# Graph network on one core: linear share of the scores in the table, slots selected by compares of one tile each

**Trace summary.** The page is one execution under the profiler, slowest core; times in us unless marked ns, Lnnn a source line. Parts: engine busy times, 40 slices in busy tenths (PEclk is TensorE's granted clock), DMA queues, the critical chain, the costliest instruction groups (busy, mean ns, idle before and its releaser), DMA issues. The chain is left out here.

```text
span 7912.9 us, 112109 instructions
## 1 busy us (share of the span) xinstructions
PE 4838.3 (61%) x32954; PEld 3963.3 (50%) x32954; DVE 4476.8 (57%) x15028; ACT 2097.8 (27%) x4735; POOL 5523.4 (70%) x5311
## 2 busy tenths in 40 slices
PE   4799887666666547777656566664555556444442
PEld 3466665566556446666635455553444444333332
DVE  9999998677777653333346666665444443111113
ACT  9454443122222241111121111112232223111110
POOL 0477777577777557777757788774777774777775
PEclk9999999788888755555577766766565558555555
DMA  0122221566666446666557766762555553333333
GB/s 15 32 56 55 53 53 35 157 162 161 158 162 160 107 87 134 134 136 134 127 149 203 205 198 200 207 197 66 156 156 156 156 156 87 99 104 104 105 104 80
DMA packets 1304014, 990.39 MB, mean 125 GB/s; under 512 B 287713, under 2 KB 1192995, under 8 KB 1303411
## 3 DMA queue, kind: packets, MB, share of 16 engines
q0 software_dynamic: 183088, 352.33, 18.0%
q1 hardware_dynamic: 700995, 378.63, 17.1%
q10 hardware_dynamic: 419328, 252.26, 11.6%
HBM read 613.75 MB, written 368.79 MB: 124 GB/s over the span
## 5 line engine op out<-in xcount | busy, mean ns | idle before, releaser
L983 POOL DMA_INDIRECT l_rows<-tab,by_src x1664 | 1813.0, 1090 | 611.0 <-issue 506.6
L983 POOL DMA_INDIRECT l_rows<-tab,by_dst x832 | 974.0, 1171 | 324.8 <-issue 237.2
L983 POOL DMA_INDIRECT l3a_rows<-tab,by_dst x832 | 804.4, 967 | 297.1 <-issue 253.3
L983 POOL DMA_INDIRECT l3b_rows<-tab,by_dst x832 | 793.5, 954 | 294.4 <-issue 253.2
L802 POOL DMA_INDIRECT sorted_dst<-pay,place_i x783 | 792.3, 1012 | 275.3 <-issue 237.8
L1129 PE MATMUL l_ps_z<-l_win,l_sel_t 128*128 128x128 f32 x3328 | 758.0, 355 | 204.6 <-DMA l_rows<-tab,by_dst 178.3
L1430 PE MATMUL l3b_ps_o<-l3b_rows,l3b_sel 128*128 128x128 f32 x1664 | 425.7, 437 | 631.3 <-DMA l3b_rows<-tab,by_dst 631.3
L1129 PEld LDWEIGHTS l_ps_z<-l_win,l_sel_t 128*128 128x128 f32 x3328 | 609.8, 251 | 227.9 <-issue 171.6
L1430 PEld LDWEIGHTS l3b_ps_o<-l3b_rows,l3b_sel 128*128 128x128 f32 x1664 | 370.5, 328 | 686.9 <-issue 686.9
L1430 PE MATMUL l3a_ps_o<-l3a_rows,l3a_sel 128*128 128x128 f32 x1664 | 402.2, 417 | 484.5 <-DMA l3a_rows<-tab,by_dst 484.5
L1457 DVE TENSOR_SCALAR l3b_sel<-iota,by_dst 128x128 f32<-128x128 f16 x832 | 186.1, 303 | 859.3 <-PE l3b_ps_o L1430 855.7
(11 more groups left out here) (423 smaller groups left out, 12349.8 us busy)
## 6 DMA issues: line engine op xcount, KB each, us to landing
parts<-l_sums ACTq DMA_DIRECT2D x416, 264.0 KB
l_win<-win SPq DMA_DIRECT2D x1664, 64.0 KB
parts<-l3a_sums SPq DMA_DIRECT2D x208, 512.0 KB, 3.0
l_row<-slot_rows ACTq DMA_DIRECT2D x624, 128.0 KB, 3.2
parts<-l_sums ACTq DMA_DIRECT2D x208, 272.0 KB, 4.0
parts<-l3b_sums SPq DMA_DIRECT2D x208, 256.0 KB, 2.4
low_bc<-lo_rows SPq DMA_DIRECT2D x194, 256.0 KB
l_rows<-tab,by_src POOLq DMA_INDIRECT x1664
```

What stands on the lines that cost most here:

```text
L983: pool.indirect_dma_start(rows[:, q, g, :], None, table, bass.IndirectOffsetOnAxis(ap=index[:, k * G + g:k * G + g + 1], axis=0))\
```

**Starting point.**

- time, median of 3 runs: 7910.9 us (7909.47 to 7912.47)
- the profiled execution, its span: 7912.9 us
- PE busy: 4838.3 us, 61%
- DVE busy: 4476.8 us, 57%
- ACT busy: 2097.8 us, 27%
- POOL busy: 5523.4 us, 70%

**Computes.**

```python
x_l, x_r = (x @ W_l + b_l), (x @ W_r + b_r)        # per node, 4 heads of 32
e = leaky_relu(x_l[src] + x_r[dst], 0.2)           # per edge, self loops included
logits = einsum('ehc,hc->eh', e, att)              # one score per edge and head
p = exp(logits - segment_max(logits, dst)[dst])
alpha = p / (segment_sum(p, dst)[dst] + 1e-16)
out = segment_sum(x_l[src] * alpha[:, :, None], dst) + bias
x = layernorm(x + elu(layernorm(out) * gamma + beta))
```

**Modification.** In load_step the weights get four more columns between W_l and W_r, each 0.2 times the sum over a head of W_l times the attention vector, and the bias likewise (tile `lean`). The table tab0 then has 132 columns: the gathered features and the linear share of the source's score for each head. In the first attention pass L1161 and L1217 go. L1208 becomes max(z, 0) times 0.8 times the attention vector, written into 32 of 33 columns a head; ACT copies the gathered row's share of the score into the 33rd, and the sum over 33 gives the score. (The target's linear share is the same for all edges of a node and drops out of the softmax.) In both attention passes the compare L1223 becomes four compares, each of one tile's column numbers with a scalar per partition. Setting up, the attention vector is scaled once, and `same` gets a tile of its own.

```diff
-        loads = [(c.w0[:, 0:D], w["L0_gnn_W_l"]), (c.w0[:, D:2 * D], w["L0_gnn_W_r"]),
+        loads = [(c.w0[:, 0:D], w["L0_gnn_W_l"]), (c.w0[:, D + HEADS:], w["L0_gnn_W_r"]),
...
+        tw = 2 * D + HEADS
+        tab = kit.sb("load_tab", [P, 2, CB, tw])
+        bias_bc = kit.sb("load_bias", [P, tw])
+        lean = kit.sb("load_lean", [P, 2, D])
...
-                for table, c0 in ((tab0, 0), (c.win0, D)):
+                for table, c0, c1 in ((tab0, 0, D + HEADS), (c.win0, D + HEADS, tw)):
...
+                        if n == 0:
+                            pe.wait_ge(lean_done, 1)
                         if n == 1:
-                            pe.wait_ge(bias_done, 1)
+                            pe.wait_ge(bias_done, 2)
...
-            act.activation(bias_bc[:], po[1], ACT.Copy).then_inc(bias_done, 1)
+            act.activation(bias_bc[:, 0:D], po[1][:, 0:D], ACT.Copy).then_inc(bias_done, 1)
+            act.activation(bias_bc[:, D + HEADS:], po[1][:, D:2 * D], ACT.Copy).then_inc(bias_done, 1)
...
+            dve.scalar_tensor_tensor(lean[:, 0], c.w0[:, 0:D], LEAK, c.att[:], ALU.mult, ALU.mult).then_inc(leaned, 1)
...
+            dve.tensor_reduce(c.w0[:, D:D + HEADS], lean[:, 0].rearrange("p (h c) -> p h c", h=HEADS), AX.X, ALU.add)\
+               .then_inc(lean_done, 1)
...
+            dve.scalar_tensor_tensor(lean[:, 1], bias_bc[:, 0:D], LEAK, c.att[:], ALU.mult, ALU.mult)\
+               .then_inc(leaned, 1)
+            dve.wait_ge(leaned, 2)
+            dve.tensor_reduce(bias_bc[:, D:D + HEADS], lean[:, 1].rearrange("p (h c) -> p h c", h=HEADS), AX.X,
+                              ALU.add).then_inc(lean_done, 1)
...
-    rw = 2 * D if dot else D
-    v0 = rw - D
+    rw = 2 * D if dot else D + heads
+    v0 = D if dot else 0
+    pw = width if dot else width + 1
...
-        z = kit.sb(f"{name}_z", [P, 2, G * D])
-        prod = kit.sb(f"{name}_prod", [P, 2, G * D])
+        prod = kit.sb(f"{name}_prod", [P, 2, G, heads, pw])
+        att = kit.sb(f"{name}_att", [P, D]) if not dot else None
...
-                if k < GROUPS and not dot:
-                    act.wait_ge(z_done, k + 1)
-                    wait_count(act, prod_done, k - 1)
-                    act.activation(z[:, k % 2], ps_z[k % 2].rearrange("p g d -> p (g d)"), ACT.Relu, scale=1.0 - LEAK)\
-                       .then_inc(relu_done, 1)
+                if 0 <= k - 1 < GROUPS and not dot:
+                    j = k - 1
+                    act.wait_ge(landed[j % RING], landed_before[j % RING] + 16 * G * (j // RING + 1))
+                    if j < 2:
+                        act.wait_ge(bounds, 5)
+                    wait_count(act, score_done, j - 1)
+                    act.activation(prod[:, j % 2, :, :, width], rows[:, j % RING, :, D:], ACT.Copy)\
+                       .then_inc(flat_done, 1)
...
-                        dve.wait_ge(relu_done, j + 1)
-                        of = z[:, j % 2].rearrange("p (g d) -> p g d", g=G)
-                        dve.scalar_tensor_tensor(of, ps_z[j % 2], LEAK, of, ALU.mult, ALU.add).then_inc(leaky_done, 1)
+                        dve.wait_ge(z_done, j + 1)
+                        dve.scalar_tensor_tensor(prod[:, j % 2, :, :, 0:width],
+                                                 ps_z[j % 2].rearrange("p g (h d) -> p g h d", h=heads), 0.0,
+                                                 replicate(att[:].rearrange("p (h d) -> p h d", h=heads), 1, G),
+                                                 ALU.max, ALU.mult).then_inc(prod_done, 1)
...
-                if 0 <= k - 1 < GROUPS and not dot:
-                    j = k - 1
-                    dve.wait_ge(leaky_done, j + 1)
-                    dve.tensor_tensor(prod[:, j % 2].rearrange("p (g d) -> p g d", g=G),
-                                      z[:, j % 2].rearrange("p (g d) -> p g d", g=G),
-                                      replicate(c.att[:], 1, G), ALU.mult).then_inc(prod_done, 1)
...
-                    dve.tensor_tensor(sel[:, j % 3], replicate(c.iota16[:, 0:P], 1, G),
-                                      replicate(slot[:, j * G:j * G + G], 2, P), ALU.is_equal)
+                    for g in range(G):
+                        dve.tensor_single_scalar(sel[:, j % 3, g], c.iota16[:, 0:P],
+                                                 slot[:, j * G + g:j * G + g + 1], ALU.is_equal)
...
                     dve.wait_ge(prod_done, j + 1)
+                    if not dot:
+                        dve.wait_ge(flat_done, j + 1)
...
-    tab0, tab1, tab2 = dram("tab0", (NP, D)), dram("tab1", (NP, D + 4)), dram("tab2", (NP, 2 * D))
+    tab0, tab1, tab2 = dram("tab0", (NP, D + HEADS)), dram("tab1", (NP, D + 4)), dram("tab2", (NP, 2 * D))
```

More of the change, by code:

```diff
@@ L826, in load_step @@
         xt = kit.sb("load_xt", [P, 2, G, P])
-        tab = kit.sb("load_tab", [P, 2, CB, 2 * D])
-        bias_bc = kit.sb("load_bias", [P, 2 * D])
+        tw = 2 * D + HEADS
+        tab = kit.sb("load_tab", [P, 2, CB, tw])
+        bias_bc = kit.sb("load_bias", [P, tw])
+        lean = kit.sb("load_lean", [P, 2, D])
         px = [kit.ps(f"load_px{i}", [P, G, P]) for i in range(2)]
-        po = [kit.ps(f"load_po{i}", [P, 2 * D]) for i in range(2)]
+        po = [kit.ps(f"load_po{i}", [P, tw]) for i in range(2)]
         ps_end = kit.ps("load_ps_end", [NT, 2, P])
@@ L841, in load_step @@
         bias_ps, bias_done = kit.sem("load_bias_ps"), kit.sem("load_bias_done")
+        leaned, lean_done = kit.sem("load_leaned"), kit.sem("load_lean_done")
         stored = [kit.sem(f"load_stored{b}") for b in range(2)]
@@ L869, in _ @@
         def _(pe):
-            pe.matmul(po[1], c.one_rows[:], c.bias_rows[:, 0:2 * D], start=True, stop=True).then_inc(bias_ps, 1)
+            pe.matmul(po[1][:, 0:2 * D], c.one_rows[:], c.bias_rows[:, 0:2 * D], start=True, stop=True)\
+              .then_inc(bias_ps, 1)
             pe.wait_ge(ends, 3)
@@ L950, in _ @@
             dve.reciprocal(c.inv[:], c.inv[:])
-            dve.wait_ge(bias_done, 1)
+            dve.wait_ge(bias_done, 2)
+            dve.scalar_tensor_tensor(lean[:, 1], bias_bc[:, 0:D], LEAK, c.att[:], ALU.mult, ALU.mult)\
[3 more added lines that the diff above has]
+                              ALU.add).then_inc(lean_done, 1)
+            dve.wait_ge(lean_done, 2)
             evict(0)
@@ L1036 @@
 OB = 4
+HEADS = 4
 def attention_pass(nc, c, name, key, heads, dot, table, window_table, runs, slot_rows):
@@ L1069, in attention_pass @@
         sums = kit.sb(f"{name}_sums", [P, OB, G, w])
-        last = prod[0:8].rearrange("p j d -> p (j d)")[:, 0:T]
-        same = z[0:8].rearrange("p j d -> p (j d)")[:, 0:T]
+        last = prod[0:8].rearrange("p j g h d -> p (j g h d)")[:, 0:T]
+        same = kit.sb(f"{name}_same", [8, T])
         ps_z = [kit.ps(f"{name}_ps_z{i}", [P, G, D]) for i in range(2)]
@@ L1124, in _ @@
                     pe.wait_ge(win_in[b], 16 * G * (k // WB + 1))
-                    wait_count(pe, z_free, k - 1)
+                    wait_count(pe, prod_done, k - 1)
                     if not dot:
@@ L1130, in _ @@
                         if not dot:
-                            mm = pe.matmul(ps_z[k % 2][:, g], c.ident[:], rows[:, q, g], start=False, stop=True)
+                            mm = pe.matmul(ps_z[k % 2][:, g], c.ident[:], rows[:, q, g, 0:D], start=False, stop=True)
                     mm.then_inc(z_done, 1)
@@ L1181, in _ @@
         def _(dve):
+            if not dot:
+                dve.tensor_single_scalar(att[:], c.att[:], 1.0 - LEAK, ALU.mult).then_inc(att_done, 1)
             carry_bounds(dve, c, key, last, same, bounds)
             if not dot:
+                dve.wait_ge(att_done, 1)
                 carry_masks(dve, c, key, masks)
@@ L1202, in _ @@
                         dve.wait_ge(landed[j % RING], landed_before[j % RING] + 16 * G * (j // RING + 1))
-                        dve.tensor_tensor(prod[:, j % 2].rearrange("p (g d) -> p g d", g=G), ps_z[j % 2],
+                        dve.tensor_tensor(prod[:, j % 2].rearrange("p g h d -> p g (h d)"), ps_z[j % 2],
                                           rows[:, j % RING, :, 0:D], ALU.mult).then_inc(prod_done, 1)
                     else:
-                        dve.wait_ge(relu_done, j + 1)
-                        of = z[:, j % 2].rearrange("p (g d) -> p g d", g=G)
-                        dve.scalar_tensor_tensor(of, ps_z[j % 2], LEAK, of, ALU.mult, ALU.add).then_inc(leaky_done, 1)
+                        dve.wait_ge(z_done, j + 1)
[3 more added lines that the diff above has]
+                                                 ALU.max, ALU.mult).then_inc(prod_done, 1)
                 if 0 <= k - 2 < GROUPS:
@@ L1233, in _ @@
                     dve.tensor_tensor(val[:, j % 2, :, 0:D].rearrange("p g (h d) -> p g h d", h=heads),
-                                      rows[:, j % RING, :, v0:].rearrange("p g (h d) -> p g h d", h=heads),
```

(6 more changed lines are left out.)

9 lines of the change are left out of this document (4 added, 5 removed).

**Effect.** The kernel now needs 1.8% less time.

The changed kernel takes 7764.5 us in the median (7758.5 to 7773.1, 4 runs) against 7910.2 for the kernel before in the same comparison: a ratio of 0.9818, 95% interval 0.9807 to 0.9830, 146 us less. I had said 7650 us, 256 less. The direction and the place were right, the size was not.

The account below looks back on a forecast made before the run. POOL alone was taken to bound both attention passes. Second pass -146, first pass -112, load step +2 gave -256 us off 7910.9: 7655, stated as 7650 us; 8-in-10 range 7545 to 7765.

Parts of the forecast that it names:

- the excess over 5.02 us a group: Attention passes: time beyond four undisturbed gathers with issue, put down to DVE's holds; 0.88 and 1.04 us per group, 399 us.
- The price of the holds that remain: Both attention passes after: L1212, L1229 with L1233, and L1190 cost 0.45, scaled 0.34 us per group; period 5.36 us.
- A compare of one tile holds too briefly to matter and lets POOL in between.: Four new compares in both attention passes: no hold of their own taken; bounds 0 and 0.8 us of hold.
- What L1217 is worth is its hold: First attention pass: removing L1217 removes its hold in front of L1223, leaving 0.34 us per group; pass gains 112 us.
- ACT's new order: First attention pass: ACT's queue released a group earlier, shortening the lag, not POOL's train; worth 0, up to 16 us.
- The second pass's phase estimate: Second attention pass: from timeline phases, delays settle near half the overlap; 0.1 to 0.45 us per group, containing 0.34.
- DMA and PE carry the faster passes: Attention passes: DMA share rises from 0.70 to 0.79 in the second; PE's clock no lower in the first.
- Rival 3: DMA ends the second attention pass at 5.66 us per group, or PE the first at 5.5; both: 7747 us; chance 12%.
- Rows of 528 bytes: First attention pass gathers: longer rows than the former 512 bytes, priced 0, at worst 13 us.
- Rival 2: Attention passes: every group has a gather locked at L1229 and L1233, losing 0.87 us; 37 us gained, 7875; chance 12%.
- Its halved number, 7760: Attention passes: the kernel's time if only half of rival 2's locking of gathers onto L1229 and L1233 occurs, 7760 us.

Follow-up runs that it names:

- the fastest version: Kernel after, plus product weights read from PSUM, compares split two and two, and the 512-wide compare L1214 cut into four: 7568.2 us, ratio 0.9562 to the kernel before.

**Why the prediction was partly wrong.**

*POOL bounds both passes, and the excess over 5.02 us a group is DVE's holds.* Right. The whole difference of the two kernels lies in the length of gathers, and the experiment with the weights from PSUM took 151 us of excess away by changing where one operand lies.

*The price of the holds that remain, 0.45 scaled to 0.34 us per group.* This is the step that failed. Measured: 1152 / 208 - 5.02 = 0.52 us in the first pass and 1187 / 208 - 5.02 = 0.69 in the second, so -76 and -74 us where I had -112 and -146. These 36 and 72 us are the whole miss. The longest gather of the second pass lasts 2.47 us, where I had said that none would reach 1.9. The miss has two parts.

*"A compare of one tile holds too briefly to matter and lets POOL in between."* So it did in the edge pass, in the sum passes, in the first pass without the share, and as four of L1214. In the second pass, behind the scan, it did not: gathers caught there waited to the end of the third compare with the product harmless, and to the end of the product in the kernel after, 84 us in all. I had taken one row of one pass for a property of the instruction; the earlier trace rows already showed a hold across L1229, which should have warned me. Rival 1 thus had its mechanism half right, and the wrong sign: it had the kernel slower.

*"What L1217 is worth is its hold", and ACT's new order "worth 0".* Wrong, and the more instructive miss. The earlier trace rows say that the product waits 305.5 us in the first pass, 296.3 of it for ACT. I read that as slack that may go for nothing. That wait kept the product away from the rest of the train. With the share it closes up behind the difference, and the train is longer: share alone, +106 us in the first pass. Whether L1161's going or ACT's new order ended the wait, no run tells apart. In the full change this gives back what L1217's hold was worth, which the weights from PSUM show: with the product harmless the share gains 73 us of the first pass, otherwise 16, and nothing that can be measured in the whole kernel.

*The second pass's phase estimate, 0.1 to 0.45.* Its assumption was a train that ends in a steady state with one late gather a group. Where four compares hold and the product stands behind them, the train is near 2 us again, and the estimate has nothing to stand on. It allowed up to 0.45 us of excess a group; the pass shows 0.69.

*DMA and PE carry the faster passes.* Right: 0.75 of DMA in the second pass after, 0.83 in the fastest version, where POOL's busy time and its 0.304 us between gathers still add up to the pass. PE's granted clock in the first pass was 0.89 after 0.86, so no lower, as forecast. Rival 3 is out. Rows of 528 bytes cost nothing visible: the median gather of the first layer lasts 952 ns before and after.

*Rival 2* (locked onto the product) explains 45 + 28 us of excess, not the 0.87 us in each group that it asked for. Its halved number, 7760, lies by the measured 7764.5 by luck: more of the excess, 84 + 29 us in the compares and 31 in the difference, begins elsewhere.

The Trainium skill ("SBUF — State Buffer", section "Who interferes with whom") infers that tensor_tensor does not stall GpSimd in the making of descriptors for its DMAs. Changing the product's second input from SBUF to PSUM shortened the mean gather of the first pass from 1080 to 987 ns, so here it does.

**What to carry to other kernels.**

If GpSimd's gathers are the bound, count for how long DVE holds them up, not how busy DVE is: an operand moved from SBUF to PSUM was worth as much as the removal of two instructions and the new selection together (0.9831 and 0.9818). Before taking a wait away, ask which instructions it keeps apart; a shorter chain can close up port-holding instructions to a train and cost more than it saves. When an instruction is harmless in one place, check it in the very neighbourhood in which it will stand.

**What the runs showed of the hardware.**

A gather needs what DVE holds twice: about 0.12 us after its start, and near 0.83 us. Caught at the first point it ends 0.82 to 0.85 us after it is let in, in every pass looked at. Caught at the second, beside the 512-wide compare, it ends 0.12 or 0.13 us after the compare in 74 gathers of the first pass of before, but 0.29 or 0.30 after it in 54 of the second pass with the weights from PSUM, which nothing here explains. Instructions that held: scan, compare and product with two SBUF inputs, and the compare with a scalar of 512 columns. With one of the two inputs in PSUM none held (L1203, L1208, L1231, and L1254 in that form: 73 and 99 gathers came to their need beside it, with 0.2 and 0.7 us of excess). Gathers that did wait beside L1231, 30 with the share alone, came in the last 0.13 us ahead of the scan and waited for the scan's train.

Open is why four one-tile compares let POOL in at most places and not behind the scan in the second pass. The scan there covers 32 partitions, in the first 16; parting the compares, two behind the scan and two behind the difference, ended their excess. No run told these apart. Open is also whether a train holds as one, or each member for itself with a hold that begins before its record. In the kernel after, the product's record begins 0.97 us behind the first compare's, and a hold that begins 0.30 earlier begins at 0.67; with the product harmless the compares let go at 0.64. By this estimate from the traces two separate holds would all but meet there, and look like one train. No run parts the two.
